# Leaf numbers packed four to a value: 4 register loads in a body of 16 tiles, and offsets by shift, mask and multiply

## The diff under test

The table holds one value for four tiles, six bits for each leaf number (0 to 47 over the three networks), and one table serves both engines. A body loads 4 values on each engine where it loaded 16. The offset of a tile is worked out from the loaded value just ahead of its use: a shift (none for the first of four), a mask, and a multiply with the row's width. VectorE no longer clears a table and multiplies the leaf numbers twice, but packs them in three small operations and a fourth that converts.

```diff
@@ -57,7 +57,8 @@
 TURN_AHEAD, UP_AHEAD = 4, 2
 NB = SLOT_TILES // BT
 NBODY = NETS * NB
-TABLE = NETS * SLOT_TILES + 8
+PACK, BITS = 4, 6
+PACKED = NETS * SLOT_TILES // PACK
 LN_EPS, RMS_EPS, NORM_EPS = 1e-5, 1e-6, 1e-6
 GATE_MIN = 0.25
 
@@ -280,8 +281,8 @@
         slots = take_c(TILES * NETS).bitcast(I32)
         route = take_c(RN)
         leaf_f = take_c(NETS * SLOT_TILES)[0:1, :]
-        leaf_w1 = take_c(TABLE)[0:1, :].bitcast(I32)
-        leaf_w2 = take_c(TABLE)[0:1, :].bitcast(I32)
+        leaf_sum = take_c(PACKED)[0:1, :]
+        leaves4 = take_c(PACKED)[0:1, :].bitcast(I32)
         leaf_tmp = take_c(8)[0:NR, :]
         reached = take_c(SLOT_TILES)[0:NR, :]
         start_bf = take_c(2)[0:NR, :].bitcast(BF16)[:, 0:NETS]
@@ -370,6 +371,13 @@
         def up_slot(i):
 
             return ps[:, 4 + i % 2, 0:P]
+
+        MOST = (1 << BITS * PACK) - 1
+
+        def offset_of(packed, i, width):
+
+            leaf = (packed[i // PACK] >> (BITS * (i % PACK))) & ((1 << BITS) - 1)
+            return nc.s_assert_within(leaf * width, 0, (NL - 1) * width, skip_runtime_bounds_check_because=CLAMPED)
 
         def mat(name):
             return mats[:, MATS.index(name), :]
@@ -1049,14 +1057,13 @@
                 nc.scalar.activation(hid[i % 4][0:LEAF_W, :], up_slot(i)[0:LEAF_W], ACT.Relu,
                                      bias=w1_now[i % 4][0:LEAF_W, W1B:W1B + 1]).then_inc(hid_held.sem, 1)
 
-            def offsets(table, at, n, engine, limit):
-                return nc.values_load_multi_w_load_instructions(table[:, bass.ds(at, n)], engines=[engine], min_val=0, max_val=limit,
+            def load_leaves(at, n):
+                return nc.values_load_multi_w_load_instructions(leaves4[:, bass.ds(at, n)], engines=[mybir.EngineType.Activation], min_val=0, max_val=MOST,
                                                                 skip_runtime_bounds_check_because=CLAMPED)[1]
 
-            ACT_ENGINE = mybir.EngineType.Activation
-            first = offsets(leaf_w1, 4, 4, ACT_ENGINE, (NL - 1) * W1W)
+            first = load_leaves(0, 1)
             for i in range(4):
-                hold_w1(0, i, first[i])
+                hold_w1(0, i, offset_of(first, i, W1W))
             for i in range(UP_AHEAD):
                 relu(0, i)
 
@@ -1066,18 +1073,18 @@
 
             for net in range(NETS):
                 with act.Fori(net * NB, net * NB + (NB if net < NETS - 1 else NB - 1)) as it:
-                    now = offsets(leaf_w1, it * BT + 8, BT, ACT_ENGINE, (NL - 1) * W1W)
+                    now = load_leaves(it * (BT // PACK) + 1, BT // PACK)
                     for j in range(BT):
                         relu(it, j + UP_AHEAD)
-                        hold_w1(it, j + 4, now[j])
+                        hold_w1(it, j + 4, offset_of(now, j, W1W))
                         if j % GT == GT - 1:
                             store(net, it, j // GT)
-            now = offsets(leaf_w1, (NBODY - 1) * BT + 8, BT - 4, ACT_ENGINE, (NL - 1) * W1W)
+            now = load_leaves((NBODY - 1) * (BT // PACK) + 1, BT // PACK - 1)
             for j in range(BT):
                 if j + UP_AHEAD < BT:
                     relu(NBODY - 1, j + UP_AHEAD)
                 if j + 4 < BT:
-                    hold_w1(NBODY - 1, j + 4, now[j])
+                    hold_w1(NBODY - 1, j + 4, offset_of(now, j, W1W))
                 if j % GT == GT - 1:
                     store(NETS - 1, NBODY - 1, j // GT)
 
@@ -1439,14 +1446,16 @@
                 step(nc.vector.memset(held[LEAF_W:LEAF_W + 1, :], 1.0))
             for held in w1_now:
                 step(nc.vector.memset(held[:, W1W:], 0.0))
-            step(nc.vector.memset(leaf_w1, 0))
             nc.vector.memset(leaf_tmp[:, 6:7], 0.0).then_inc(leaf_count.sem, 1)
             dve.wait_ge(starts_done.sem, 1)
             for net in range(NETS):
                 at = net * SLOT_TILES
                 step(nc.vector.tensor_scalar(leaf_f[:, at:at + SLOT_TILES], ps[0:1, 6, 8 + at:8 + at + SLOT_TILES], LEAVES - 1.0, float(net * LEAVES), ALU.min, ALU.add))
-            step(nc.vector.tensor_scalar(leaf_w1[:, 4:4 + NETS * SLOT_TILES], leaf_f, float(W1W), None, ALU.mult))
-            step(nc.vector.tensor_scalar(leaf_w2[:, 0:NETS * SLOT_TILES], leaf_f, float(D), None, ALU.mult))
+            by_place = leaf_f.rearrange("p (n a) -> p a n", a=PACK)
+            step(nc.vector.scalar_tensor_tensor(leaf_sum, by_place[:, PACK - 1], float(1 << BITS), by_place[:, PACK - 2], ALU.mult, ALU.add))
+            for a in range(PACK - 3, 0, -1):
+                step(nc.vector.scalar_tensor_tensor(leaf_sum, leaf_sum, float(1 << BITS), by_place[:, a], ALU.mult, ALU.add))
+            step(nc.vector.scalar_tensor_tensor(leaves4, leaf_sum, float(1 << BITS), by_place[:, 0], ALU.mult, ALU.add))
             step(nc.vector.scalar_tensor_tensor(rank_sum, ps[:, 7, 0:TILES * NETS], float(P), rank, ALU.mult, ALU.add))
             step(nc.vector.tensor_scalar(slots, rank_sum, -1.0, None, ALU.add))
             nc.vector.memset(leaf_tmp[:, 5:6], 0.0).then_inc(planned.sem, 1)
@@ -1809,13 +1818,14 @@
                     last = mm(up_slot(i), w1_now[i % 4][:, k * LEAF_W:k * LEAF_W + P], ht[i % 4][:, k * P:(k + 1) * P], k == 0, k == K2 - 1)
                 last.then_inc(up_done.sem, 1)
 
-            def down(it, i, offset):
+            def down(it, i, packed):
+                offset = offset_of(packed, i, D)
                 pe.wait_ge(hid_held.sem, hid_held.at(it, i))
                 pe.wait_ge(y_held.sem, y_held.at(it, i - 2))
                 mm(ps[:, 6 + i % 2, 0:D], hid[i % 4], w2[:, bass.ds(offset, D)]).then_inc(down_done.sem, 1)
 
-            def offsets(at, n):
-                return nc.values_load_multi_w_load_instructions(leaf_w2[:, bass.ds(at, n)], engines=[mybir.EngineType.PE], min_val=0, max_val=(NL - 1) * D,
+            def load_leaves(at, n):
+                return nc.values_load_multi_w_load_instructions(leaves4[:, bass.ds(at, n)], engines=[mybir.EngineType.PE], min_val=0, max_val=MOST,
                                                                 skip_runtime_bounds_check_because=CLAMPED)[1]
 
             for i in range(TURN_AHEAD):
@@ -1825,19 +1835,19 @@
             with pe.Fori(0, NBODY - 1) as it:
                 turn(it, TURN_AHEAD)
                 up(it, UP_AHEAD)
-                now = offsets(it * BT, BT)
+                now = load_leaves(it * (BT // PACK), BT // PACK)
                 for j in range(BT):
                     if j:
                         turn(it, j + TURN_AHEAD)
                         up(it, j + UP_AHEAD)
-                    down(it, j, now[j])
-            now = offsets((NBODY - 1) * BT, BT)
+                    down(it, j, now)
+            now = load_leaves((NBODY - 1) * (BT // PACK), BT // PACK)
             for j in range(BT):
                 if j + TURN_AHEAD < BT:
                     turn(NBODY - 1, j + TURN_AHEAD)
                 if j + UP_AHEAD < BT:
                     up(NBODY - 1, j + UP_AHEAD)
-                down(NBODY - 1, j, now[j])
+                down(NBODY - 1, j, now)
             pe.wait_ge(y_held.sem, y_held.at(NBODY - 1, BT - 1))
```

## The computation

```python
def _fff(x, node_w, node_b, w1, b1, w2, b2):
    cur = zeros(N)
    for _ in range(4):                       # DEPTH
        score = einsum('nd,nd->n', xf, node_w[cur]) + node_b[cur]
        cur = 2 * cur + 1 + (score >= 0)
    sel = one_hot(cur - 15, 16)              # the token's leaf
    hidden = relu(einsum('nd,ldh->lnh', xf, w1) + b1) * sel   # h = 64
    return einsum('lnh,lho->no', hidden, w2) + sel @ b2       # o = 256
q, k, v = _fff(x, q...), _fff(x, k...), _fff(x, v...)
attn = softmax(einsum('bqd,bkd->bqk', q, k) / 16)
return einsum('bqk,bkd->bqd', attn, v)
```

## Where the time went without the edit

| what | before |
|---|---|
| time, median of 3 runs | 3399.28 us (3397.07 to 3404.95) |
| time of the profiled execution, its span | 3399.26 us, 3397.3 us |
| mean granted TensorE clock | 0.819 of full speed |
| TensorE matmul busy (PE) | 2615.7 us, 77% of the span |
| VectorE, ScalarE, GpSimd busy | 1927.9, 1312.0, 1282.9 us |
| leaf stage, by the page's slices and the timeline | from 2650 us to about 3013 us |
| issue, share of the chain that ended last, whole kernel | 12% |

### Profiler output for the unedited kernel

How to read it: one execution, slowest core, us unless ns; L and a number is a source line. 1 busy time by engine, 2 the same in 40 slices (tenths; PEclk the granted TensorE clock), 3 DMA queues, 4 the chain that set the end, 5 groups by cost and what they waited for, 6 DMA issues and landing times.

```text
span 3397.3 us, 132643 instructions
## 1 busy us (share of the span) xinstructions
PE 2615.7 (77%) x57720; PEld 1843.7 (54%) x57721; DVE 1927.9 (57%) x4288; ACT 1312.0 (39%) x3099; POOL 1282.9 (38%) x1797
## 2 busy tenths in 40 slices
PE   5896678889658888965888895588780688888887
PEld 4443577544358754434874443487450577765454
DVE  2458965365895626589552668865560354543323
ACT  2346155334515543451544354154330233333332
POOL 0329233141814314181422427142126771035541
PEclk9998576899766699976669997677885788989999
DMA  8500000100000110000010000001303685633432
GB/s 301 184 25 1 3 1 25 50 1 25 1 3 1 37 39 1 25 1 3 1 50 26 1 25 2 2 1 50 138 25 158 234 275 193 208 124 117 122 111 63
DMA packets 148686, 225.48 MB, mean 66 GB/s; under 512 B 11441, under 2 KB 124401, under 8 KB 147953
## 3 DMA queue, kind: packets, MB, share of 16 engines
q1 hardware_dynamic: 72432, 96.82, 8.7%
q10 hardware_dynamic: 57600, 75.51, 6.2%
q0 software_dynamic: 18432, 50.36, 4.4%
HBM read 109.39 MB, written 113.25 MB: 66 GB/s over the span
## 4 chain that ended last, share of the span: by engine, by line
PE 62%; DVE 16%; issue 12%; POOL 6%; ACT 3%; DMA 1%; SPq 0%; ACTq 0%; DVEq 0%; POOLq 0%
PE ps L1512 57%; DVE mem L1290 3%; DVE mem L1293 2%; POOL xin_slots_q L805 2%; PE ps L1801 2%; POOL mem L740 1%; PE ps L1851 1%; PE ps L1866 1%; POOL mem L744 1%; DVE mem L1300 1%; DVE mem L1261 1%; DVE mem_c L1499 1%; DVE mem L1271 1%; DVE mem L1305 1%; PE ps L1577 1%
## 5 line engine op out<-in xcount | busy, mean ns | idle before, releaser
L1512 PE MATMUL ps<-mem 32*32 32x32 f32 (+4 forms) x50656 | 1352.9, 232 | 330.3 <-issue 105.7
L1512 PEld LDWEIGHTS ps<-mem 32*32 32x32 f32 (+1 forms) x50656 | 962.0, 140 | 713.6 <-issue 648.7
L1512 PE MATMUL ps<-mem_c 128*128 128x128 f32 (+4 forms) x2152 | 528.8, 388 | 84.1 <-issue 61.4
L1512 PE MATMUL ps<-mem,mats 128*32 128x128 f32 (+3 forms) x2240 | 400.7, 370 | 146.0 <-DVE mem L1239 75.1
L1512 PEld LDWEIGHTS ps<-mem_c 128*128 128x128 f32 (+2 forms) x2152 | 320.1, 204 | 206.1 <-issue 187.8
L1512 PEld LDWEIGHTS ps<-mem,mats 128*128 128x128 f32 (+1 forms) x2240 | 277.6, 178 | 271.3 <-DVE mem L1239 89.4
L778 POOL TENSOR_TENSOR mem<-mem,tabs 128x64 f32<-128x64 f32 x1024 | 268.4, 293 | 404.6 <-PE ps L1512 313.4
L959 ACT ACTIVATE mem<-mem,tabs 128x64 f32<-128x64 f32 x1024 | 292.0, 340 | 276.2 <-PE ps L1512 236.7
L1049 ACT ACTIVATE mem_c<-ps,mem_c 64x128 f32<-64x128 f32 x240 | 87.6, 365 | 314.8 <-PE ps L1512 240.9
L1462 DVE COPY mem_c<-ps 128x256 f32<-128x256 f32 x240 | 102.3, 426 | 174.5 <-PE ps L1512 174.4
L1801 PE MATMUL ps<-mats,mem_c 128*128 128x128 f32 x480 | 99.1, 292 | 94.0 <-DMA mem_c<-xin_slots_q 89.5
(11 more groups left out here) (166 smaller groups left out, 3626.6 us busy)
## 6 DMA issues: line engine op xcount, KB each, us to landing
x_rows<-mem ACTq DMA_DIRECT2D x32, 512.0 KB, 3.1
mem_c<-x_rows SPq DMA_DIRECT2D x32, 512.0 KB, 4.5
mem<-in_x ACTq DMA_DIRECT2D x20, 512.0 KB, 6.1
xin_slots_q<-mats SPq DMA_DIRECT2D x5, 2048.0 KB, 7.5
xin_slots_k<-mats SPq DMA_DIRECT2D x5, 2048.0 KB, 7.5
xin_slots_v<-mats SPq DMA_DIRECT2D x5, 2048.0 KB, 7.5
mem_c<-xin_slots_q SPq DMA_DIRECT2D x20, 512.0 KB, 5.7
yout_slots_q<-mem_c ACTq DMA_DIRECT2D x20, 512.0 KB, 5.8
```

The lines of the kernel that those rows point to most:

```text
L1512: return nc.tensor.matmul(dst, lhsT, rhs, start=start, stop=stop)
```

## Forecast, written ahead of the run

TensorE was taken to set the leaf stage's pace: 49 (fewer loads) - 7 (ScalarE) - 5 (arithmetic) - 5 (transfers) + 8 (clock) = 40 us saved, so about 3359 us, range 3335 to 3380 us.

## Timing with the edit

Run time went down by 2.5%.

The changed kernel takes 3314.55 us (median of 4 runs, 3313.02 to 3316.78) against 3398.18 us for the kernel before beside it: a ratio of 0.9752, 95% interval 0.9735 to 0.9769, or 84 us less. The forecast was 3359 us with a range of 3335 to 3380 us. The way was right; the gain is twice the 40 us forecast.

The account below looks back on a forecast made before the run.

Parts of the forecast that it names:

- the gap at a body head: TensorE's wait at 15 body heads, about 66 us of register loads; four loads instead of 16 save 49 us.
- the clock: Behind the gaps in the leaf stage: shorter gaps give back about half a microsecond a body of granted clock, plus 8 us.
- The ScalarE term: At body heads, ScalarE keeps other work, so TensorE may wait some 0.5 us a body for a ReLU: minus 7 us.
- The 2 us of other work: In ScalarE's gap at a body head: the last copy's wait, a store and the branch, about 2 us, which stays.
- The arithmetic, 5 us: Shift, mask and multiply on TensorE's queue: 19 us if bare, taken as 5 us because the queue runs ahead.
- The number of operations: Shift, mask and multiply add 44 operations in a body on TensorE's queue, priced at 29 ns each.
- The transfers, 5 us: While GpSimd scatters, shorter bodies push the DMA engines to about 0.9 busy; some gain goes to waiting for data: minus 5 us.

## Review

### Why the time went where it did, and where the prediction was wrong

The main cause: at each of 15 body heads the kernel before loads 16 registers on TensorE and 16 on ScalarE (12 in the last), in one instruction that took TensorE 4.6 to 6.7 us, and TensorE's array stands for 3.5 to 5.6 us meanwhile and then runs some tiles at half clock. Loading 4 instead takes away 57.6 us of standing and 29 us of slow tiles, out of a stage that became 85.9 us shorter (361.2 to 275.3 us). It was shown by putting the loads back: the changed kernel with 16 registers in a burst, 12 of them unused, and its packing and arithmetic untouched, took 3402.8 us, against 3314.6 us with 4 and 3398.2 us before, and TensorE's load was back at 4.6 to 6.3 us, from 1.0 to 1.9. With 8 registers it took 3358.5 us.

Point by point:

- That the gap at a body head is the register loads, on the path, was right. The forecast took the visible gap as the whole price, so that 4 of 16 registers would leave a quarter of it: 49 us saved. But the load is longer than the gap: in the quiet part it took 4.6 to 4.8 us with 16 registers, 1.94 with 8 and 1.00 with 4, and the gaps are 3.6, 1.22 and 0.27 us, because the array still has 1.1 to 1.3 us of queued matmuls when the load starts. So the loads became 81.4 - 18.9 = 62.5 us shorter, and nearly all of it shows: the gaps fell by 57.6 us. The Trainium skill, page "Runtime: NRT & Kernel Launch", section "Instruction fetch mechanics", puts a load into a register at about 200 ns, also in bulk, and the page speaks of loads from HBM at a kernel's start; the trace has 0.24 to 0.30 us a register in the quiet part for TensorE's loads from a table in SBUF, and the measurement decides here.
- The step that failed most is the clock. The forecast gave it 8 us, half a microsecond a body, on the mean clock of 18 us behind a gap (0.84) against 23 us before it (0.93). Both averages hold half-clock tiles or a gap, and hide the two levels: in the 5 us right behind a gap the granted clock is 0.50, and a tile takes 2.13 us instead of 1.10. Counted in tiles, 28 slow ones cost 29 us, and the changed kernel has none. The Trainium skill, page "TensorE: Matmul & The Clock Gate", Part 1, says that the throttled state is the default and that activity releases it; the traces agree, with 0.50 behind the long gaps and 0.98 to 1.00 in each third of the stage where the heads' gaps are 0.26 to 1.24 us.
- The ScalarE term, 7 us lost to waiting for a ReLU, did not come: ScalarE's gap at a quiet head went from 5.6 to 1.7 us. The 2 us of other work that the forecast kept in it are 1.3 to 1.5 us; the rest is the load, 4.3 us with 16 registers and 0.31 with 4. The concern had its place, though. With ScalarE alone still loading 16 registers the kernel took 3399.1 us, no gain, because TensorE then stands 3.5 to 5.0 us for ScalarE's copy; with TensorE alone still loading 16 it took 3395.8 us. The two bursts cover each other, and the change pays only because it cuts both. The forecast did not say so.
- The arithmetic, 5 us, was about right in size. Inside a body it is hidden: the median distance of two turns at full clock is 1.10 us before and after. At a head it is not: the load starts some 0.23 us later against the array, and the first matmul behind it comes 0.11 us later, together 0.34 us at each of 14 heads, an estimate of 4.7 us. The kernel with the arithmetic and 16 registers was 5.7 us slower than the kernel before, a ratio of 1.0017 with an interval of 1.0 to 1.0033. The number of operations was too high: the list has 1.75 more a tile on TensorE's queue, of 36 ns each, not 2.75 of 29 ns.
- The transfers, 5 us, cost nothing: the DMA share went up to 0.95 as long as GpSimd scatters, above the 0.9 forecast, and TensorE has no wait for loaded rows after the stage's first tile.

So 49 - 7 - 5 - 5 + 8 = 40 us became 57.6 + 29 = 86 us, where the 57.6 us are 62.5 us of shorter loads less some 5 us of arithmetic. Of the 46 us missed, 21 are the clock, too small by a factor of three and a half, 12 are ScalarE and the transfers, which cost nothing, and the rest, about 13 us, is the load, whose hidden part was left out.

Open: ScalarE's load does not follow the count of registers. In the quiet part it took 4.3 to 4.4 us with 16 plain offsets, 2.6 to 2.7 with 8 packed, 1.6 to 2.0 with 16 from the packed table of which 4 are used, and mostly 0.31 with 4; TensorE's took 4.6 to 4.8 us with 16 from either table. No run here shows why.

### What to carry to other kernels

A burst of register loads at a loop's head stops the engine that makes it; price it by the duration of the load instruction itself, which the view of its line has, on TensorE 0.24 to 0.30 us a register in the quiet part here, less the 1.1 to 1.3 us of matmuls already queued; and look whether another engine has a burst at the same place, since cutting one of two parallel bursts can be worth nothing. When a gap on TensorE goes away, count the slow tiles behind it one by one in the timeline and add them: an average of the granted clock over a body hides them. Packing several small numbers into one register is cheap where the unpacking runs ahead of the array; here it cost about 0.34 us at a loop's head, where the queue is behind, and nothing elsewhere.

### What the runs showed that was not expected

The 16 loads of one engine were nearly hidden behind the 16 of the other: 3399.1 and 3395.8 us with one of them cut, 3314.6 us with both. Loads spread one to a tile kept TensorE's clock at 0.99 to 1.00 but lengthened the tiles, from 1.14 to 1.26 us with the heads (three of four stayed at 1.10 us, the fourth took 1.73), so 3353.9 us: the same number of registers is neither free when spread nor as dear as in a burst. While GpSimd scattered, the same load of 16 registers on TensorE took 5.0 to 6.7 us and afterwards 4.6 to 4.8 us (in the last body, outside the loop, 5.8 us), and left gaps of 4.6 to 5.6 and 3.5 to 3.7 us (4.5 us); what in that traffic makes a load dearer no run here separates.
